# An own order of work for each engine in a decoder layer's merged stage, and cross-attention's probabilities and values as float16 halves

**Trace summary.** One profiled execution on the slowest core, in us unless ns is written; L12 is line 12 of the kernel. 1 busy time (PEld: TensorE's weight loads), 2 busy tenths in 40 slices (PEclk: granted clock), 3 DMA queues, 4 the chain that ended last, 5 costly groups with the idle time before them and its releaser, 6 DMA issues. The chain is left out here.

```text
span 1942.7 us, 36047 instructions
## 1 busy us (share of the span) xinstructions
PE 1749.3 (90%) x12048; PEld 1294.6 (67%) x12048; DVE 1181.9 (61%) x1875; ACT 1114.9 (57%) x2845; POOL 859.1 (44%) x662
## 2 busy tenths in 40 slices
PE   4578888888788599999999999999999889999998
PEld 3356666666666477777777777777777655555555
DVE  6356656566654555655456555555456587778876
ACT  2456556656554365566555655566556556666664
POOL 0226335245242154454445544554445326666664
PEclk9689999899889899999999999999999999999999
DMA  6122222222222211102011111101010111111102
GB/s 231 54 93 88 94 83 83 82 88 78 77 87 99 65 33 44 44 16 60 22 43 43 42 33 43 43 11 59 27 43 23 44 55 39 44 43 39 42 0 87
DMA packets 101543, 113.02 MB, mean 58 GB/s; under 512 B 11968, under 2 KB 69952, under 8 KB 100800
## 3 DMA queue, kind: packets, MB, share of 16 engines
q1 hardware_dynamic: 96448, 110.18, 17.9%
q10 hardware_dynamic: 4992, 1.48, 0.3%
HBM read 87.52 MB, written 24.12 MB: 57 GB/s over the span
## 5 line engine op out<-in xcount | busy, mean ns | idle before, releaser
L1409 ACT ACTIVATE pr_x<-psX,mx_x 128x64 f32<-128x64 f32 x512 | 152.4, 324 | 220.8 <-DVE mx_x L1486 220.8
L1450 POOL TENSOR_TENSOR pr_x<-pr_x,rinv_x 128x512 f32<-128x512 f32 x64 | 66.8, 1043 | 401.8 <-DVE rinv_x L1492 401.8
L114 PE MATMUL psX<-xtx_h,wq_h 128*128 128x512 f32 x512 | 213.4, 417 | 3.9 <-issue 3.9
L1441 POOL TENSOR_TENSOR swx<-swx,sinx 128x512 f32<-128x512 f32 x128 | 173.4, 1355 | 92.1 <-ACT swx L1392 90.2
L114 PE MATMUL psX<-wo_h,ot_h 128*128 128x512 f32 x512 | 205.9, 402 | 0.0
L116 PE MATMUL psX<-xtx_h,wq_l 128*128 128x512 f32 x512 | 201.4, 393 | 0.0
L115 PE MATMUL psX<-xtx_l,wq_h 128*128 128x512 f32 x512 | 201.2, 393 | 0.0
L115 PE MATMUL psX<-wo_l,ot_h 128*128 128x512 f32 x512 | 199.7, 390 | 0.0
L116 PE MATMUL psX<-wo_h,ot_l 128*128 128x512 f32 x512 | 199.3, 389 | 0.0
L1444 POOL TENSOR_TENSOR t1x<-t1x,swx 128x512 f32<-128x512 f32 x128 | 179.8, 1405 | 18.7 <-POOL swx L1441 0.4
L1652 PE MATMUL psF<-xtf_h,wgu 128*128 128x512 f16 x448 | 171.1, 382 | 10.4 <-ACT gate_a L1697 3.8
(11 more groups left out here) (206 smaller groups left out, 4781.1 us busy)
## 6 DMA issues: line engine op xcount, KB each, us to landing
w_raw<-in_wv SPq DMA_DIRECT2D x32, 256.0 KB, 3.3
w_raw<-in_wk SPq DMA_DIRECT2D x32, 256.0 KB, 3.0
v_scratch<-v_out SPq DMA_DIRECT2D x32, 256.0 KB, 3.2
k_scratch<-k_out SPq DMA_DIRECT2D x32, 256.0 KB, 2.5
stage_x<-in_wq SPq DMA_DIRECT2D x32, 256.0 KB, 2.7
k_x<-k_scratch SPq DMA_DIRECT2D x32, 256.0 KB, 3.4
v_x<-v_scratch SPq DMA_DIRECT2D x32, 256.0 KB, 3.4
stage_x<-in_wo SPq DMA_DIRECT2D x32, 256.0 KB, 2.6
```

Source lines behind the costliest of these rows:

```text
L114: nc.tensor.matmul(out, wh, xh, start=first, stop=False)
L1409: last = nc.scalar.activation(pr[:, o:o + S], psS[n][:, c * S:(c + 1) * S], ACT.Exp, bias=mx[:, n * 8 + c:n * 8 + c + 1], accum_out=sums[: ...
L1441: nc.gpsimd.tensor_tensor(sw[:, o:o + GT], sw[:, o:o + GT], sinx[:, c:c + GT], ALU.mult).then_inc(s_t2.sem, 1)
```

**Starting point.**

| | before |
|---|---|
| median of 3 runs | 1943.9 us |
| the profiled execution, its time and its span | 1944.52 us, 1942.7 us |
| mean granted clock of TensorE | 0.956 of full speed |
| busy over the span: PE, DVE, ACT, POOL | 1749.3, 1181.9, 1114.9, 859.1 us |
| 60 to 200 us (merged): PE busy, granted clock | 106.84 us of 140, 0.85 |
| 350 to 500 us (merged): PE busy, granted clock | 126.96 us of 150, 0.91 |
| 500 to 640 us (merged): PE busy, granted clock | 109.05 us of 140, 0.90 |
| 760 to 1250 us (cross-attention): PE and DVE busy, clock | 488.84 and 274.63 us of 490, 1.00 |
| 1640 to 1942 us (feed-forward): PE busy, granted clock | 295.51 us of 302, 0.99 |

**Reference program.**

```python
# self-attention: 32 heads of 16, 8 key/value groups, rope, causal
x = x + attn(layernorm(x), w_qkv, b_qkv, w_dense, b_dense)

# cross-attention: 32 heads of 128, 8 key/value groups, rope, mask over the keys
q = layernorm(x) @ Wq                        # Wq (512, 4096)
k, v = ctx @ Wk, ctx @ Wv                    # each (512, 1024)
attn = softmax(rope(q) @ rope(k).T / sqrt(128) + mask)
x = x + (attn @ v) @ Wo                      # Wo (4096, 512)

# feed-forward: int4 weights with scales for groups of 128, 1792 wide
h = silu(layernorm(x) @ Wg.T) * (layernorm(x) @ Wu.T)
x = x + h @ Wd.T
```

**Modification.** In the merged stage the one list of steps becomes five, one for each engine, all made from one table of places. The context is loaded already transposed, so TensorE no longer transposes it. The values are stored to DRAM as two float16 halves, and one VectorE operation makes the low one. In cross-attention the probabilities are also split into float16 halves, with one more VectorE operation for each unit (64 in all), and probabilities times values becomes 12 float16 matmuls of 256 columns where it was 4 in float32; the order of these steps in a section changes too.

```diff
-        LN, LN_T = (-10, -10, -9, -8), (-10, -9, -8, -7)
-        ...
-            unit("softmax", 0)
-            put("ln", LN)
-            put("krope", KEY, 2)
-            put("w", SPLIT)
-            ...
-            unit("turn", 1)
-            unit("pv", 2)
-            unit("score", -1, 8, 2)
-            ...
+        AT = {
+            "unit": (0, 1, 2, ...),
+            "pair": (-1, 1, 3, 5, 7, 9, 11, 13),
+            ...
+            "ct": (2, 2, 3, 3),
+            "ct_next": (2, 2, 9, 13),
+            "ck": (6, 7, 8, 9, 12, 13, 15, 15),
+            "cv": (3, 4, 5, 5, 11, 14, 14, 16),
+            ...
+        }
+        ON_PE = (
+            ("v", "v", 0), ("pv", "unit", 2), ("v_turn", "v_turn", 1), ("turn", "unit", 1),
+            ("score", "pair", 0), ("proj", "proj", 0), ("dense", "dense", 0), ("lnT", "lnT", 0),
+            ("ck", "ck", 0), ("y", "y", 0), ("cv", "cv", 0),
+        )
+        ON_DVE = (
+            ("exp_odd", "odd", 0), ("v_out", "v", 1), ("rope_lo_rest", "proj", 4), ("lnT_out", "lnT", 1),
+            ("v_turn_out", "v_turn", 1), ("exp_even", "even", 0), ("ct_out", "ct", 0), ("krope", "ck", 3),
+            ("proj_out", "proj", 1), ("rope_lo", "proj", 3), ("dense_out", "dense", 1), ("y_out", "y", 1),
+            ("cv_out", "cv", 1), ("ln", "ln", 0), ("norm", "norm", 0), ("ck_out", "ck", 1), ("turn", "unit", 1),
+        )
+        ...
-                if kind == "ct":
-                    pe.wait_ge(c_in[n % 2].sem, c_in[n % 2].at(i, n // 2))
-                    for k in range(KT):
-                        c = (n % 2) * D + k * P
-                        last = nc.tensor.transpose(bank[use][:, k * P:(k + 1) * P], cin[:, c:c + P], ident[:, :])
-                    last.then_inc(x_cp.sem, 1)
...
-                    pe.wait_ge(x_cl.sem, x_cl.at(i, t))
+                    pe.wait_ge(x_cl.sem, x_cl.at(i, 3))
...
+                if kind == "cv_out":
+                    v.wait_ge(v_h.sem, v_h.at(i, n))
+                    nc.vector.tensor_tensor(value_half(n, 1), bank.of("cv", n)[:, :].rearrange("p (g d) -> p g d", d=HD_X),
+                                            value_half(n, 0), ALU.subtract).then_inc(v_s.sem, 1)
```

```diff
             out = [("w2", tg, 0), ("N", tg, 1), ("q", nxt, 0), ("w2", tg, 1), ("T", tg, 0), ("q", nxt, 1),
-                   ("w2", tg, 2), ("PV", tg, 0), ("rope", nxt, 0), ("w2", tg, 3), ("q", nxt, 2), ("T", tg, 1),
+                   ("w2", tg, 2), ("T", tg, 1), ("rope", nxt, 0), ("w2", tg, 3), ("PV", tg, 0), ("q", nxt, 2),
...
-                    for b in range(2):
-                        for t in range(2):
-                            rows = slice(b * S, (b + 1) * S)
-                            vc = (tg % 2) * 512 + (2 * n + t) * HD_X
-                            last = nc.tensor.matmul(psO[b][:, t * 256:(t + 1) * 256], vt[rows, vc:vc + HD_X],
-                                                    pt[rows, n * 512 + t * 256:n * 512 + (t + 1) * 256], start=True, stop=True)
+                    for t in range(2):
+                        vc, pc = (tg % 2) * 1024 + (2 * n + t) * 256, n * 512 + t * 256
+                        for term, (a, p_) in enumerate(((0, pt_h), (0, pt_l), (1, pt_h))):
+                            for b in range(2):
+                                rows = slice(b * S, (b + 1) * S)
+                                last = nc.tensor.matmul(psO[b][:, t * 256:(t + 1) * 256], vt[rows, vc + a * HD_X:vc + (a + 1) * HD_X],
+                                                        p_[rows, pc:pc + 256], start=(term == 0), stop=(term == 2))
...
+                if kind == "T":
+                    u = 2 * tg + n
+                    sl = slice(n * 512, (n + 1) * 512)
+                    v.wait_ge(s_pt.sem, s_pt.at(i, u))
+                    nc.vector.tensor_tensor(pt_l[:, sl], psS[n][:, :], pt_h[:, sl], ALU.subtract).then_inc(s_pl.sem, 1)
```

More of the change, by code:

```diff
@@ L338, in build @@
         self_attention_and_keys_values(nc, at, io, locals())
+        ln_signals = [Signal(nc, outer, f"ln_{n}") for n in ("xn", "xnT_psum", "xT_hi", "xT_lo")]
         ffn = FfnHead(nc, outer, at, locals())
@@ L366, in self_attention_and_keys_values @@
     ks = at("k_out", LOW + 120, [2 * 2 * GT], F16)
-    vs = at("v_out", LOW + 124, [2 * 512], F32)
+    vs = at("v_out", LOW + 124, [2 * 1024], F16)
     VW = HD_SELF + 1
@@ L409, in self_attention_and_keys_values @@
         k_out = [sig(f"k_stored{r}", 4, 16) for r in range(2)]
-        v_p, v_s = sig("v_psum", 8), sig("v_sbuf", 8)
+        v_p, v_h, v_s = sig("v_psum", 8), sig("v_hi", 8), sig("v_sbuf", 8)
         v_out = [sig(f"v_stored{r}", 4, 16) for r in range(2)]
@@ L430, in self_attention_and_keys_values @@
[L430 to L443, removed]
-            unit("softmax", 0)
-            put("ln", LN)
-            put("krope", KEY, 2)
-            put("w", SPLIT)
-            unit("dense_out", 17, 4)
-            put("lnT_out", LN_T, 1)
-            put("ct_out", CT, 1)
-            unit("turn", 1)
-            unit("pv", 2)
-            unit("score", -1, 8, 2)
[L457 to L486, removed]
+        AT = {
+            "unit": (0, 1, 2, 3, 4, 5, 6, 7, 8, 9, 10, 11, 12, 13, 14, 15),
+            "pair": (-1, 1, 3, 5, 7, 9, 11, 13),
+            "even": (0, 2, 4, 6, 8, 10, 12, 14),
+            "odd": (1, 3, 5, 7, 9, 11, 13, 15),
+            "norm": (3, 5, 7, 9, 11, 13, 15, 17),
+            "dense": (16, 17, 18, 19),
+            "y": (17, 18, 19, 20),
+            "ln": (-10, -10, -10, -9),
+            "lnT": (-10, -10, -8, -7),
+            "proj": (-6, -6, -3, 1, 5),
+            "spread": (-3, 1, 5, 8),
+            "v": (-5,),
+            "v_turn": (0,),
+            "ct": (2, 2, 3, 3),
+            "ct_next": (2, 2, 9, 13),
[4 rows of a table added]
+        }
@@ new lines, in self_attention_and_keys_values @@
+        ON_SP = (
+            ("w", "w", 0),
+            ("spread", "spread", 0),
+            ("ct_next", "ct_next", 0),
+            ("krope", "ck", 2),
+            ("cs", "cs", 0),
+            ("cv_out", "cv", 1),
+        )
+        ON_PE = (
+            ("v", "v", 0),
+            ("pv", "unit", 2),
+            ("v_turn", "v_turn", 1),
+            ("turn", "unit", 1),
+            ("score", "pair", 0),
+            ("proj", "proj", 0),
+            ("dense", "dense", 0),
+            ("lnT", "lnT", 0),
+            ("ck", "ck", 0),
+            ("y", "y", 0),
+            ("cv", "cv", 0),
+        )
@@ new lines, in self_attention_and_keys_values @@
+        ON_ACT = (
+            ("lnT_out", "lnT", 1),
+            ("krope", "ck", 3),
+            ("w", "w", 0),
+            ("proj_out", "proj", 1),
+            ("ck_out", "ck", 1),
+            ("dense_out", "dense", 1),
+            ("cv_out", "cv", 1),
+            ("turn", "unit", 1),
+            ("exp_even", "even", 0),
+            ("rope_hi", "proj", 2),
+            ("ct_out", "ct", -1),
+            ("exp_odd", "odd", 0),
+            ("v_turn_out", "v_turn", 0),
+        )
+        ON_POOL = (
+            ("rope_lo", "proj", 3),
+            ("krope", "ck", 2),
+            ("w", "w", 0),
+            ("proj_out", "proj", 1),
+            ("ck_out", "ck", 1),
+            ("lnT_out", "lnT", 1),
+        )
@@ new lines, in self_attention_and_keys_values @@
+        ON_DVE = (
+            ("exp_odd", "odd", 0),
+            ("v_out", "v", 1),
+            ("rope_lo_rest", "proj", 4),
+            ("lnT_out", "lnT", 1),
+            ("v_turn_out", "v_turn", 1),
+            ("exp_even", "even", 0),
+            ("ct_out", "ct", 0),
+            ("krope", "ck", 3),
+            ("proj_out", "proj", 1),
+            ("rope_lo", "proj", 3),
+            ("dense_out", "dense", 1),
+            ("y_out", "y", 1),
+            ("cv_out", "cv", 1),
+            ("ln", "ln", 0),
+            ("norm", "norm", 0),
+            ("ck_out", "ck", 1),
+            ("turn", "unit", 1),
+        )
@@ new lines, in steps_of @@
+        def steps_of(order):
+            found = []
+            for s in range(FIRST, FIRST + UNITS):
+                for kind, base, lag in order:
+                    for n, place in enumerate(AT[base]):
+                        for ahead in range(2):
+                            if place + lag == s - ahead * UNITS:
+                                found.append((kind, n, ahead))
+            assert len(found) == sum(len(AT[base]) for _, base, _ in order)
+            return found
+        USES = ("lnT", "v", "v_turn", "proj", "dense", "y", "ck", "cv")
@@ L488, in turn_steps @@
+        uses = [x for x in steps_of(ON_PE) if x[0] in USES]
+        def turn_steps(i, steps):
             if type(i) is int:
@@ L493, in readers @@
             return {"lnT": [s_xl], "v": [s_v32], "v_turn": [s_vl], "proj": [s_t1], "dense": [s_cl],
-                    "y": [s_xr], "ct": [x_cl], "ck": [k_t1], "cv": [v_s]}[kind]
+                    "y": [s_xr], "ck": [k_t1], "cv": [v_s]}[kind]
         class Products:
```

(104 more changed lines are left out.)

26 lines of the change are left out of this document (8 added, 18 removed), and 2 rows, old and new, of the table AT.

**Forecast.** Cross-attention was taken as bound by TensorE, the merged stage by no engine's sum but by waits. 1943.9 - 11 - 37 + 3 = 1899, taken as 1904 us for returning waits; range 1862 to 1948.

**Outcome.** The edit saved 4.5% of the run time.

| | before | after |
|---|---|---|
| median | 1942.18 us (4 runs) | 1853.74 us (4 runs, 1852.93 to 1857.54) |
| ratio, 95% interval | | 0.9547 [0.9514, 0.9581] |
| the profiled execution, its time and its span | 1944.52 us, 1942.7 us | 1853.16 us, 1851.4 us |
| mean granted clock of TensorE | 0.956 | 0.970 |
| busy: PE, DVE, ACT, POOL | 1749.3, 1181.9, 1114.9, 859.1 us | 1699.3, 1247.5, 1119.0, 869.0 us |

The account below looks back on a forecast made before the run.

Parts of the forecast that it names:

- Cross-attention bound by TensorE, the merged stage by waits: Cross-attention: TensorE busy 488.84 of 490 us; merged stage: no engine's sum binds, PE idles where another engine's queue is late.
- The five orders take away a third of 112 us of idle time, 37 us: Merged stage: each engine takes what is ready first, saving 37 of about 112 us of idle PE.
- The further 5 us: Whole kernel: part of the gap returns as new waits at the fixed places, so 1899 us becomes 1904.
- A higher granted clock may follow, and counts for nothing: TensorE's clock, 0.94 in the merged stage, may rise with fewer gaps; nothing was counted for it.
- 64 transposes, 11 us: Merged stage: 64 transposes fewer on PE, 11 us off the kernel's time.
- The new VectorE work fits into idle time: Merged stage: 32 new operations, 22 us, fit DVE's idle time; cross-attention: 64, 44 us, against over 200 us idle.
- Float16 probabilities times values, no change and 3 us on top: Cross-attention: six pairs take 1.15 us a unit against 1.16 before, so no change; 3 us added for imperfect overlap.
- 0.75 ns a column: Cross-attention: float16 speed taken as 382 / 512, making a new matmul of 256 columns 0.19 us.
- pairs on the two halves of the rows overlap: Cross-attention: the twelve matmuls overlap in pairs, as self-attention's score matmuls at 0.039 us; if not, 73 us more, near 1972.

**Why the prediction was right in direction and half the size.**

The main cause of the 88 us is that each engine of the merged stage got an order of its own, at places that suit it, so that an engine stands less at the head of its queue waiting for another while work that TensorE needs lies ready behind. Put back into one list at the places of before, with all else of the change kept, the kernel took 1957.7 us against 1853.7. With the new places but one list it took 1952.6 us, and with own orders at the places of before 1914.7: the orders alone gain 43 us, and the places 61 us on top of them. Of the 104 us, 35 hang on where ScalarE's exponentials stand: moving them near the front of its order, with nothing else changed, brought 1888.9 us. ScalarE then waited 91 us for VectorE to make their operands; in the changed kernel it stands idle ahead of them for 0.1 us, and in the kernel before for 176.0.

By term, the merged stage lost 53.8 us of TensorE's idle time and 33.7 us of its busy time: 22.5 by a higher granted clock and 11.2 for the transposes. Cross-attention lost 6.0 us.

- **Cross-attention bound by TensorE, the merged stage by waits: right.** The merged stage gave 87.5 us of the 91.3 us of span.
- **The five orders take away a third of 112 us of idle time, 37 us: the term that was mis-sized.** The prediction called it an estimate that no row proves. Idle time of TensorE fell by 53.8 us, half of it. The prediction looked at TensorE's own waits, none of which comes to more than about 12 us in all for one pair of operations, and did not ask for the other engines'. ScalarE's, 176 us ahead of one kind of operation on an engine that was busy for 329 us of 575, said that the order of its queue and not its load made it late. The further 5 us that the prediction took off its gain for waits that come back did not show either.
- **A higher granted clock may follow, and counts for nothing: the step that failed.** It gave 22.5 us, as the stage's granted clock went from 0.90 to 0.95. A gap of 2.05 us in the kernel before was followed by matmuls that started every 0.43 us and not every 0.23. Six kernels have the same products in the merged stage and differ in where the steps stand or in whether the values are halved. In them TensorE's busy time follows its idle time: 428.0 us at 52.1 of idle, 432.0 at 55.6, 441.6 at 78.1, 450.3 at 98.2, 461.9 at 126.1 and 460.2 at 130.5. From 55.6 to 130.5 that is 28 us for 75, or 0.38 us of slower matmuls for each us of gaps. This is a comparison of whole kernels; no run changed the gaps alone.
- **64 transposes, 11 us: busy time, not shown to be time.** With one list, the places of before and the float16 halves, loading the context transposed turned 10.9 us of busy time into 9.7 us of idle. Whether it gives more with the new orders was not tried.
- **The new VectorE work fits into idle time: half right.** Its 32 operations cost 16.7 us of the merged stage in the old order and 7.5 in the new one; in cross-attention TensorE waits 12.9 us for the low half of the probabilities.
- **Float16 probabilities times values, no change and 3 us on top: mis-sized.** The prediction took 0.75 ns a column from the mean duration of a 512-column matmul. That is how long one lasts, not how often one starts. That pairs on the two halves of the rows overlap was right, but not by the row that it gave: 0.039 us a score matmul is less than 64 columns at 0.75 ns, 0.048 us, and more than 64 at the true 0.45 ns, 0.029 us. The timeline of the kernel before does show it:

```profile
374.36 0.23 PE L688 MATMUL psA<-ka,qm_h 64*128 64x64 f16 x4
...
375.04 0.19 PE L688 MATMUL psA<-ka,qm_l 64*128 64x64 f16 x2
```

From the first of these starts to the second, 0.68 us later, 46 score matmuls start: one every 0.015 us, half of 0.029.

The timeline of the kernel before has matmuls of 512 columns every 0.23 us, 0.45 ns a column, at a granted clock of 1.00, and the old product of probabilities and values from 1002.85 to 1003.92:

```profile
1002.30 0.39 PE L115 MATMUL psX<-xtx_l,wq_h 128*128 128x512 f32 x1
1002.53 0.39 PE L116 MATMUL psX<-xtx_h,wq_l 128*128 128x512 f32 x1
1002.85 1.14 PE L1343 MATMUL psX<-pt_x,v_x 64*128 64x256 f32 x8
1003.92 0.50 PE L114 MATMUL psX<-wo_h,ot_h 128*128 128x512 f32 x1
```

In the changed kernel the twelve float16 matmuls come in six pairs, one every 0.11 us:

```profile
1011.21 0.28 PE L1389 MATMUL psX<-pt_x_hi,v_x 64*128 64x256 f16 x2
1011.33 0.27 PE L1389 MATMUL psX<-pt_x_lo,v_x 64*128 64x256 f16 x2
1011.43 0.38 PE L1389 MATMUL psX<-pt_x_hi,v_x 64*128 64x256 f16 x4
1011.65 0.27 PE L1389 MATMUL psX<-pt_x_lo,v_x 64*128 64x256 f16 x2
1011.76 0.27 PE L1389 MATMUL psX<-pt_x_hi,v_x 64*128 64x256 f16 x2
1011.96 0.50 PE L114 MATMUL psX<-xtx_h,wq_h 128*128 128x512 f32 x1
```

From start to the next product's start that is 0.75 us and was 1.07, so 0.32 us less in each of 64 units, an estimate of 20 us by these two places, where the prediction had 3 us more. Over the whole of cross-attention PE's busy time fell by 17.3 us and its idle time rose by 11.3, from 2.4 to 13.7 us. The groups of the changed kernel show where: PE waits for VectorE's new operations (first line), each of which takes 0.69 us (second line).

```profile
L1389 PE MATMUL psX<-pt_x_hi,v_x 64*128 64x256 f16 x512 | 54.3, 276 | 13.6 <-DVE pt_x_lo L1543 12.9 <-DVE ot_l L1551 0.7
...
L1543 DVE TENSOR_TENSOR pt_x_lo<-psX,pt_x_hi 128x512 f16<-128x512 f32 x64 | 44.0, 687 | 0.8 <-ACT pt_x_hi L1462 0.8
```

Cross-attention as a whole took 6.0 us less. With the new merged stage, values in float32 and cross-attention as before, the kernel took 1849.1 us against 1853.7, so the halves moved the whole by nothing that can be told. The overlap (twelve matmuls of 256 columns in six pairs, one pair every 0.11 us) agrees with the Trainium skill, "TensorE: Matmul & The Clock Gate", section "The mechanism" of its part on packing small matmuls, which says that tiles in different row groups overlap.

How much of the remaining 69 us of the orders and places belongs to TensorE's, VectorE's or GpSimd's own order was not tried, and that these 69 us come from waits at the head of queues too is argued and not shown. With own orders at the places of before, ScalarE's wait ahead of the exponentials was down to 7.1 us while TensorE was still idle for 98.2, so the 61 us of the places lie in other waits.

**What to carry to other kernels.**

Where several engines share one software pipeline and none is full, look at what each of them waits for at the head of its queue, not only at the waits of the busiest: a long idle time ahead of one kind of operation on a helper engine can mean that work which others need stands ready behind it. Where that operation stands in that one engine's order was worth 35 us here, and 64 removed transposes were worth 11 us of busy time at most. Price a gap on TensorE at more than its length when it is followed by slow matmuls, and price a matmul by the distance from start to start in a timeline, not by its mean duration. An added operation is cheap or dear by the orders and places around it: 32 of them cost 16.7 us of a stage in one arrangement and 7.5 in another.

**What the runs showed of the hardware.**

A gap of only 2.05 us, between stretches with a granted clock of 1.00, was followed by 3.45 us at 0.53, and over six kernels with the same products this second cost came to 0.38 us for each us of gaps in the merged stage. A gap of 1.51 us was followed by no such stretch. Six pairs of float16 matmuls of 256 columns on 64 rows each, with accumulation in two banks, start every 0.11 us a pair; one such matmul alone is 0.115 us at 0.45 ns a column, so the second of a pair is nearly free. The float32 product that they replace took 1.07 us for four matmuls, which the trace records as eight; the six pairs took 0.75.
